# A graph layer: periods of 45 edge tiles, node tiles in 13 ticks, and counts taken from the one-hots in bfloat16

## The edit

The tiles of a period are now 14 dense and 31 gathered, 45 in all. There are 36 periods, 1157 ticks with a gathered or raw tile where there were 1185, two more dense batches, and 5 tiles behind the last period. The node tile's mixing moves from a TensorE matmul with a diagonal matrix to VectorE, which works on the sums before they are normalised; its steps take 13 ticks. The reduction of a chunk's one-hots on VectorE is gone: TensorE counts with one bfloat16 matmul for each tile, whose moving operand is the upper half of each float32 of the one-hots. The counts of the dense batch are spread in bfloat16 too.

```diff
-CHS = (6, 5) * 3
+CHS = (6, 5, 5) + (5,) * 3
...
-                start[t] = max(start[t], start[t - 2] + 17)
+                start[t] = max(start[t], start[t - 2] + 13)
...
+        hot_b = gh[:, 4 * CH * D:4 * CH * (D + WIN)].bitcast(BF16).rearrange(
+            "p (s c w k) -> p s c w k", s=4, c=CH, k=2)[:, :, :, :, 1]
+        ones_b = sb("ones_b", [P, P], BF16)
...
-            def mix(t, q):
-                pe.wait_ge(u_aT, t + 1)
-                nc.tensor.matmul(pY[q], aT[q], diag_a[:, :], start=True, stop=True).then_inc(u_y, 1)
...
             def begin_chunk(s):
-                pe.wait_ge(hot_ready, s + 1)
+                pe.wait_ge(hot_made, s + 1)
                 if s >= 2:
                     pe.wait_ge(sums_set, added["chunk", s - 2])
-                nc.tensor.matmul(psC[s % 2], ones[:, :], hot_sum[:, s % 4, :], start=True, stop=True)
+                n = chunk_tiles(s)
+                for k in range(n):
+                    nc.tensor.matmul(psC[s % 2], ones_b[:, :], hot_b[:, s % 4, k, :], start=k == 0, stop=k == n - 1)
...
-                nc.tensor.matmul(pD, d_sum[:, 0:D], spot[:, :], start=True, stop=True)
-                nc.tensor.matmul(pDc, d_sum[:, D:2 * D], spot[:, :], start=True, stop=True).then_inc(d_turned, 1)
+                nc.tensor.matmul(pD, d_sum[:, :], spot[:, :], start=True, stop=True)
+                nc.tensor.matmul(pDc, d_cnt[:, :], spot_b, start=True, stop=True).then_inc(d_turned, 1)
...
                         if o == 5:
                             turn_agg(t, q)
                         if o == 7:
-                            mix(t, q)
+                            turn_fx(t, q)
+                        if o == 9:
+                            hidden(t, q)
                         if o == 11:
-                            turn_fx(t, q)
-                        if o == 13:
-                            hidden(t, q)
-                        if o == 15:
                             project(t, q)
...
-            def ready_counts(s):
-                dve.wait_ge(hot_made, s + 1)
-                nc.vector.tensor_reduce(hot_sum[:, s % 4, :], hot[:, s % 4, 0:chunk_tiles(s), :].rearrange("p k w -> p w k"),
-                                        AX.X, ALU.add).then_inc(hot_ready, 1)
...
             def agg_norm(t, q, n):
+                dve.wait_ge(u_var, t + 1)
+                nc.vector.scalar_tensor_tensor(out=mixed[q], in0=pSum[q], scalar=mv2[:, q, 0:1], in1=by_agg,
+                                               op0=ALU.subtract, op1=ALU.mult).then_inc(u_part, 1)
...
             def weigh_h(t, q, n):
                 dve.wait_ge(u_h, t + 1)
-                nc.vector.tensor_tensor(hn[q], hn[q], diag_h[:, :], ALU.mult).then_inc(u_hw, 1)
+                nc.vector.tensor_tensor(hn[q], hn[q], by_h, ALU.mult).then_inc(u_hw, 1)
+                dve.wait_ge(u_hw, 2 * t + 1)
+                nc.vector.tensor_tensor(hn[q], hn[q], by_one, ALU.add).then_inc(u_hw, 1)
...
             def mix_stats(t, q, n):
-                dve.wait_ge(u_hw, t + 1)
-                dve.wait_ge(u_y, t + 1)
-                nc.vector.tensor_tensor(mixed[q], hn[q], pY[q], ALU.add).then_inc(u_mixed, 1)
+                dve.wait_ge(u_hw, 2 * t + 2)
+                dve.wait_ge(u_scale, t + 1)
+                dve.wait_ge(u_part, t + 1)
+                nc.vector.scalar_tensor_tensor(out=mixed[q], in0=mixed[q], scalar=small[:, q, 4:5], in1=hn[q],
+                                               op0=ALU.mult, op1=ALU.add).then_inc(u_mixed, 1)
```

More of the change, by code:

```diff
@@ L146, in gnn_kernel @@
             if t > 1:
-                start[t] = max(start[t], start[t - 2] + 17)
+                start[t] = max(start[t], start[t - 2] + 13)
     T_LAST = begins(NP)
-    free = [start[t] + 17 for t in range(done[NP - 1] - 2, done[NP - 1])]
+    free = [start[t] + 13 for t in range(done[NP - 1] - 2, done[NP - 1])]
     free = dict(zip((done[NP - 1] % 2, 1 - done[NP - 1] % 2), free)) | {2: T_LAST, 3: T_LAST}
@@ L158, in gnn_kernel @@
         start[t] = max(free[lane[t]], after[t], start[t - 1] + 2)
-        free[lane[t]] = start[t] + 17
-    TICKS_ALL = start[NT - 1] + 18
+        free[lane[t]] = start[t] + 13
+    TICKS_ALL = start[NT - 1] + 14
     before = [None] * NT
@@ L164, in gnn_kernel @@
         before[t] = max((i for i in range(t) if lane[i] == lane[t]), default=None)
-        assert before[t] is None or start[t] >= start[before[t]] + 17
+        assert before[t] is None or start[t] >= start[before[t]] + 13
         assert t == 0 or start[t] > start[t - 1]
     def nodes_at(p):
-        return [(t, p - start[t]) for t in range(NT) if 0 <= p - start[t] < 18]
+        return [(t, p - start[t]) for t in range(NT) if 0 <= p - start[t] < 14]
     def sums_after(t):
@@ L240, in gnn_kernel @@
         hot = part(gh, 4 * CH * D, 4, CH, WIN)
-        nodes = sb("nodes", [P, 4 * WIDTH + 18 * D])
+        nodes = sb("nodes", [P, 4 * WIDTH + 16 * D])
         both = nodes[:, 0:4 * WIDTH].rearrange("p (s k n) -> p s k n", s=2, k=2)
@@ L252, in lane_buffers @@
                 [part(blocks, (2 * i + q) * D, D) for q in range(2)]
-        xn, hn, mixed, z1, aT, z2, fT, hid, res = (lane_buffers(i) for i in range(9))
+        xn, hn, mixed, z1, aT, fT, hid, res = (lane_buffers(i) for i in range(8))
+        z2 = z1
         src_raw = part(gh, 0, EB, P).bitcast(I32)
@@ L271, in gnn_kernel @@
         rel = ones_hot[0:1, 0:ND + NS]
-        hot_sum = sb("hot_sum", [P, 4, WIN])
+        hot_b = gh[:, 4 * CH * D:4 * CH * (D + WIN)].bitcast(BF16).rearrange(
+            "p (s c w k) -> p s c w k", s=4, c=CH, k=2)[:, :, :, :, 1]
+        ones_b = sb("ones_b", [P, P], BF16)
         idx = sb("idx", [P, EB * P], I32)
@@ L298, in gnn_kernel @@
         vec = sb("vec", [P, 5])
-        vec2 = sb("vec2", [P, 2])
-        diag_h = sb("diag_h", [P, P])
-        diag_a = sb("diag_a", [P, P])
+        vec2 = sb("vec2", [P, 4])
+        spread3 = sb("spread3", [P, 3, P])
+        by_h, by_agg, by_one = (spread3[:, i, :] for i in range(3))
         st1 = sb("st1", [P, 2, BATCH, 6])
@@ L319, in gnn_kernel @@
         mv3 = sb("mv3", [P, 4, 2])
-        d_sum = sb("d_sum", [DCOL, 2 * D])
+        d_sum = sb("d_sum", [DCOL, D])
+        d_cnt = sb("d_cnt", [DCOL, D], BF16)
         spot = sb("spot", [DCOL, P])
+        spot_b = spot[:, :].bitcast(BF16).rearrange("p (n k) -> p n k", k=2)[:, :, 1]
         drow = e_h[0:1, :].bitcast(I32)
@@ L337, in gnn_kernel @@
         psD = ps[0:DCOL, 4, 0:3 * D + 1]
-        pSum, pY, pOut, pT = ([ps[:, bank, a:a + P] for bank in (5, 6, 2, 3)] for a in (0, 128, 256, 384))
+        pSum, pOut, pT = ([ps[:, bank, a:a + P] for bank in (5, 6, 2, 3)] for a in (0, 256, 384))
         pCnt = [ps[:, bank, 256:257] for bank in (5, 6, 2, 3)]
@@ L364, in gnn_kernel @@
         gathers_begun = sem("gathers_begun")
-        hot_made, hot_ready, chunk_used = sem("hot_made"), sem("hot_ready"), sem("chunk_used")
+        hot_made, chunk_used = sem("hot_made"), sem("chunk_used")
         sums_set = sem("sums_set")
@@ L372, in gnn_kernel @@
             sem(n) for n in ("u_h", "u_hw", "u_mixed", "u_shift", "u_shift2", "w_spread"))
-        u_sums = sem("u_sums")
-        u_raw, u_small, u_var, u_std, u_scale, u_z1, u_z1T, u_aT, u_y = (
-            sem(n) for n in ("u_raw", "u_small", "u_var", "u_std", "u_scale", "u_z1", "u_z1T", "u_aT", "u_y"))
+        u_sums, u_part = sem("u_sums"), sem("u_part")
+        u_raw, u_small, u_var, u_std, u_scale, u_z1, u_z1T, u_aT = (
+            sem(n) for n in ("u_raw", "u_small", "u_var", "u_std", "u_scale", "u_z1", "u_z1T", "u_aT"))
         u_var2, u_std2, u_scale2, u_z2, u_z2T, u_fT, u_hid, u_hids, u_o, u_res = (
@@ L612, in _ @@
             turn_edges(dst_f, dst_turned)
-            pe.wait_ge(diag_set, 2)
-            nc.tensor.matmul(ps[:, 7, P:2 * P], ones[:, :], diag_h[:, :], start=True, stop=True).then_inc(w_spread, 1)
+            pe.wait_ge(diag_set, 3)
+            nc.tensor.matmul(ps[:, 7, P:4 * P], ones[:, :], spread3[:, :, :].rearrange("p k d -> p (k d)"), start=True, stop=True).then_inc(w_spread, 1)
             pe.wait_ge(dst_set, 1)
@@ L640, in turn_agg, with turn_fx @@
                 nc.tensor.transpose(pT[q], z1[q], ident[:, :]).then_inc(u_z1T, 1)
-            def mix(t, q):
+            def turn_fx(t, q):
                 pe.wait_ge(u_aT, t + 1)
-                nc.tensor.matmul(pY[q], aT[q], diag_a[:, :], start=True, stop=True).then_inc(u_y, 1)
-            def turn_fx(t, q):
                 pe.wait_ge(u_z2, t + 1)
@@ L768, in one_node @@
                     sums(t, q, acc[:, q, 0:P], cnt[:, q, 0:P], earlier)
-                    for f in (turn_agg, mix, turn_fx, hidden, project):
+                    for f in (turn_agg, turn_fx, hidden, project):
                         f(t, q)
@@ L947, in _ @@
                     for t, o in nodes_at(p):
-                        if o == 5:
+                        if o == 2:
                             if lane[t] > 1:
@@ L959, in _ @@
```

(32 more changed lines are left out.)

## The program it belongs to

```python
h = relu(layernorm(x))
msg = relu(h[src] @ W1a.T) @ W1b.T
sums = segment_sum(msg, dst, n); cnt = segment_sum(ones, dst, n)
agg = layer_norm(sums / maximum(cnt, 1.0), ln1_g, ln1_b)
fx = layer_norm(h + (h - agg) * w, ln2_g, ln2_b)
out = x + relu(concat([fx, agg], 1) @ W2a.T) @ W2b.T
```

## Where the time went without the edit

| | before |
|---|---|
| time, median of 3 | 1545.25 us |
| the profiled execution: time, span | 1552.69 us, 1550.6 us |
| TensorE busy (matmul / weight load) | 91% / 69% |
| VectorE, ScalarE, GpSimd busy | 78%, 69%, 75% |
| mean granted TensorE clock | 0.953 |
| chain that ended last | GpSimd's gathers 57%, issue 19%, TensorE 13%, VectorE 8% |

### One profiled run, no edit

The page is one execution under the profiler, slowest core; times in us unless marked ns, Lnnn a source line. Parts: engine busy times, 40 slices in busy tenths (PEclk is TensorE's granted clock), DMA queues, the critical chain, the costliest instruction groups (busy, mean ns, idle before and its releaser), DMA issues.

```text
span 1550.6 us, 35594 instructions
## 1 busy us (share of the span) xinstructions
PE 1403.8 (91%) x9509; PEld 1064.4 (69%) x9509; DVE 1216.6 (78%) x4759; ACT 1070.5 (69%) x2625; POOL 1165.2 (75%) x1195
## 2 busy tenths in 40 slices
PE   3643899999999999999999999999999999999987
PEld 3632677777777677677767777677767777677655
DVE  5879788888888888788878888788878888787743
ACT  3926777777777777677767777777767777677623
POOL 7768777777777777777777777777777777777774
PEclk7965799999999999999999999999999999999995
DMA  8831122222222222222222222222222222222221
GB/s 215 221 92 43 45 56 67 63 62 61 62 64 60 63 64 63 60 64 64 62 60 63 63 62 64 56 64 64 63 59 65 62 64 63 60 64 62 62 66 40
DMA packets 97866, 107.64 MB, mean 69 GB/s; under 512 B 24710, under 2 KB 78714, under 8 KB 97674
## 3 DMA queue, kind: packets, MB, share of 16 engines
q0 software_dynamic: 37920, 77.74, 19.5%
q1 hardware_dynamic: 59754, 27.67, 6.4%
HBM read 92.50 MB, written 12.82 MB: 68 GB/s over the span
## 4 chain that ended last, share of the span: by engine, by line
POOL 57%; issue 19%; PE 13%; DVE 8%; ACT 1%; DMA 1%; DVEq 1%; SPq 0%; ACTq 0%; POOLq 0%
POOL gh L528 57%; PE ps L703 5%; PE ps L692 2%; PE ps L681 2%; PE ps L599 1%; DVE blocks L1165 1%; DVE ones_hot L1217 1%; DVE mem L1204 1%; DVE mem L1200 1%; ACT blocks L866 1%; PE ps L590 0%; DVE st L1136 0%; DVE hot_sum L1230 0%; DMA gh<-in_src_dram 0%; DVE gh L1224 0%
## 5 line engine op out<-in xcount | busy, mean ns | idle before, releaser
L528 POOL DMA_INDIRECT gh<-messages,idx x1121 | 1101.5, 983 | 346.1 <-issue 340.4
L866 ACT CAST blocks<-ps 128x396 f32 (+1 forms) x1428 | 720.7, 505 | 309.2 <-PE ps L692 215.3
L703 PE MATMUL ps<-mem,blocks 128*128 128x385 bf16 x3332 | 720.1, 327 | 0.0
L681 PEld LDWEIGHTS ps<-gh 128*128 128x128 f32 x2370 | 410.3, 196 | 116.5 <-DMA gh<-messages,idx 66.4
L692 PE MATMUL ps<-ones_hot 128*128 128x396 bf16 (+1 forms) x1428 | 439.3, 333 | 37.9 <-ACT blocks L866 20.3
L681 PE MATMUL ps<-gh 128*128 128x64 f32 x2370 | 427.0, 264 | 29.4 <-DMA gh<-messages,idx 26.8
L1217 DVE TENSOR_SCALAR ones_hot<-iota_r,key 128x396 bf16<-128x396 f16 (+1 forms) x1428 | 445.7, 331 | 0.8 <-issue 0.4
L703 PEld LDWEIGHTS ps<-mem,blocks 128*128 128x128 bf16 x3332 | 325.0, 98 | 166.7 <-issue 0.5
L692 PEld LDWEIGHTS ps<-ones_hot 128*128 128x128 bf16 x1428 | 161.1, 114 | 78.6 <-issue 35.5
L1230 DVE TENSOR_REDUCE hot_sum<-gh 128x64 f32<-128x384 f32 x215 | 160.0, 744 | 0.2
L1238 DVE TENSOR_TENSOR nodes<-nodes,ps 128x128 f32 x215 | 61.7, 287 | 104.7 <-PE ps L681 68.2
(11 more groups left out here) (199 smaller groups left out, 1566.5 us busy)
## 6 DMA issues: line engine op xcount, KB each, us to landing
gh<-messages,idx POOLq DMA_INDIRECT x1121, 3.0
nodes<-in_x_dram SPq DMA_DIRECT2D x95, 64.0 KB
out_dram<-nodes SPq DMA_DIRECT2D x95, 64.0 KB
mem<-in_x_dram SPq DMA_DIRECT2D x13, 448.0 KB
messages<-mem SPq DMA_DIRECT2D x12, 448.0 KB, 3.5
messages<-blocks SPq DMA_DIRECT2D x2, 448.0 KB, 3.0
mem<-in_x_dram,idx POOLq DMA_INDIRECT x54
gh<-in_src_dram SPq DMA_DIRECT2D x1, 768.0 KB
```

The costliest lines, as they stand in the source:

```text
L528: return nc.gpsimd.indirect_dma_start(out=gat[:, s % 4, k * D:(k + 1) * D], out_offset=None, in_=table, in_offset=bass.IndirectOffsetOnAxi ...
L681: last = nc.tensor.matmul(psS[s % 2], gat[:, s % 4, k * D:(k + 1) * D], hot[:, s % 4, k, :], start=k == 0, stop=k == n - 1)
L703: last = nc.tensor.matmul(psD, A[:, hi, 0:DCOL], parts[:, hi, 0:3 * D + 1], start=hi == 0, stop=hi == NT - 1)
L866: nc.scalar.copy(A[:, hi0:hi1, ds(at, DWIN)], psA[b % 2][:, 0:n].rearrange("p (i c) -> p i c", c=DWIN)).then_inc(taken, 1)
```

## A guess before measuring

GpSimd's gathers were taken to set the pace, with TensorE's period as long after the change. Gathers saved, stalls and tail: -35.6 + 9 + 5 = -21.6 us, giving 1524 us, range 1510 to 1549.

## Timing with the edit

Change in run time: +3.5%.

The changed kernel takes 1600.47 us (median of 4 runs, 1600.03 to 1602.25) beside 1546.57 us for the kernel before: ratio 1.035, 95% interval [1.033, 1.0371]. The forecast was 1524 us.

What follows compares the result with a forecast made beforehand.

Steps and rivals of the forecast that it cites:

- what paced the kernel before: In the periods: GpSimd sets the pace, one gather every 1.272 us, with no idle time waiting for buffers.
- TensorE's own work: TensorE's matmuls in a period: 35 us before, 36 or 37 with small stalls; near 36 to 37 us after.
- the new counting: On TensorE: 31 small bfloat16 matmuls a period at perhaps 0.06 us, against 1.0 us before, so +0.9 us.
- the mixing: On TensorE: the mixing matmuls leave, taking 0.8 us off each period.
- the way to a slower kernel that the forecast named: Counting loads cost 0.1 us or more, TensorE needs 38 us a period, kernel about 1558 us; chance of slower 0.12.
- the step from TensorE's work to the length of a period: TensorE's period is as long as GpSimd's new 36.8 us, losing 0.2 to 0.3 us in each of 36, about 9 us.
- ScalarE is hardly touched; neither is near its limit: VectorE trades six chunk reductions a period for two 128-wide passes a node tile; ScalarE barely changes; neither is near its limit.
- The tail: From the last gather to the end: five tiles follow, four node tiles are left together, 5 us more.

## Afterwards

### Why the prediction was wrong

**The main cause.** The changed kernel is slower because a period kept its length, 39.29 us after and 39.26 before, while there are 36 instead of 34. The added 79.4 us are set against 24.4 us less after the last period and 7.3 us less before the first. The period kept its length because TensorE now waits at its builds for ScalarE's copies, each of which frees one of the two accumulators of the builds. Between 400 and 1400 us 194 builds start late (over 0.27 us after the matmul before), each 0.14 to 0.15 us after the end of the copy that it needs, and 80 us are lost at them; in the kernel before it were 80 builds and 22 us. A large part of that comes from ScalarE's order: the square root of the mixed row's variance is listed ahead of the tick's copies, and VectorE finishes that variance in the same tick. With that one root moved behind the copies, every step kept in its tick, the kernel took 1567.7 us instead of 1600.5: 33 of the 54 us of loss came back. With the node steps spread over 17 ticks again it took 1558.6 us, and with both 1538.0 us, 10 us less than the kernel before beside it. The two gains overlap (62 us together, not 33 and 42), and how much of the 42 is the root's was not separated.

**Right: what paced the kernel before.** The forecast had GpSimd issue a gather every 1.27 us with nothing else to wait for. Moving ScalarE's root in the kernel before gained nothing (1554.3 us beside 1548.0), and the changed kernel's GpSimd, 112.6 us of 1000 waiting for buffers, shows what it looks like when it does not pace.

**Right: TensorE's own work.** The forecast was 36 to 37 us a period before and after. The sums of median pitches by line are 37.9 and 36.4 us, those by pairs of neighbouring lines 36.2 and 35.9, so it was in place or up to 1 us low for before and in place for after. The forecast let the new counting add 0.9 us to a period and the mixing take 0.8 off it; the new mixing and counting together took 1.3 us off it: with the new periods and 17 ticks in both, the old mixing and counting took 1604.6 us and the new 1558.6. The counting was put at 0.06 us a matmul, and slower at 0.1 or more; five of them in a row took 0.15 us, 0.03 each:

```profile
803.50 0.31 PE L683 MATMUL ps<-gh,ones_b 128*128 128x64 bf16 x5
803.65 0.41 PE L691 MATMUL ps<-gh 128*128 128x64 f32 x2
```

So the way to a slower kernel that the forecast named, a period of 38 us from the counting loads, was not the one that came.

The Trainium skill, Perfetto Trace Analysis, section Tensor Engine Instruction (MATMUL, LD_WEIGHTS), says that the profiler estimates a matmul's end rather than seeing it. In the trace an apply is listed at 0.327 us and the next starts 0.163 us later, so listed lengths overlap. TensorE's 89% busy therefore hides how much of a period is waiting; the pitches give it.

**Wrong: the step from TensorE's work to the length of a period.** The forecast added 0.2 to 0.3 us of stalls to GpSimd's 36.8 us, 9 us in all, because TensorE's work was just under GpSimd's. Measured are 39.29 us, 2.5 us over 36.8, or 90 us in 36 periods. This is the term that failed. TensorE's work was 1.4 us a period under GpSimd's pace before, by line medians, and with 36.4 beside 36.8 that room is 0.4 us (3.1 and about 0.9 by pairs of lines). There is less room to make up a stall. But thin room is not all of it, for the new node schedule made more stalls by itself: with the old 34 periods and everything else of the change TensorE's work was 36.8 us a period beside GpSimd's 39.3, a period took 40.6, and the kernel 1581.5 us. That stalls of one size cost nothing before and all of their length after is argued from these sums; no run shows it alone.

**Wrong: "ScalarE is hardly touched; neither is near its limit".** By its busy share that is so, 69% before and 70% after. But the change moved ScalarE's steps to other ticks, and each of its steps stands in one fixed order with the 42 copies of a period. Each copy frees one of only two accumulators. A wait of 0.95 us ahead of a 0.29 us root delayed the copy behind it, and the build waited 1.38 us. The forecast never asked in which tick each input is made. `mix_stats`, which makes the variance on VectorE, and `std_mix`, the root on ScalarE, share a tick in the old schedule as well, the node tile's tick 8. In the kernel before, with 33 ticks a period, the root waited 0.5 us at most between 400 and 1400 us. With 31 ticks a period the root of the third node tile falls on the tick of the batch's reduction, and with 17-tick node tiles it waited 1.33 us there and a build 1.52.

The Trainium skill, Trainium Architecture — The Big Picture, section Inside one NeuronCore, says that each engine runs its own instruction stream and that they meet only through semaphores. The trace shows the other side of it: in one stream, a wait for one node tile's variance holds up a copy that has nothing to do with that node tile.

**Wrong: that the one-hots are late.** It was not in the forecast, but was the first theory behind it: 96 us of 1000 are listed as waits of builds on VectorE's one-hots, so one-hots made a tick earlier should help. They changed nothing, 1599.4 us with 13 ticks and 1558.2 with 17. Moving the root, which touches no one-hot, took those listed waits from 96 to 70 us (53.2 of weight loads and 16.9 of matmuls). A build waits for two things, its one-hots and a free accumulator, and the profile named the wrong one: at all 194 late builds the one-hots had been done longer than the copy.

**The tail.** The forecast let it grow by 5 us from the last gather to the end. It is measured here from the last tile's matmul, a mark that both kernels have: from it to the end it is 15.6 us before and 22.9 after, 7.3 us more. From the last period's end on it is 24.4 us shorter, since 22 tiles less follow.

**What stays open.** With 17 ticks and the root moved a period is 37.43 us, 0.6 over GpSimd's 36.8, and the kernel 14 us over the forecast. ScalarE's copies are a candidate. A copy that waits for the one before it starts 0.69 us after it, 0.49 for the copy and 0.19 until the next begins, and 17 of the 47 us lost at late builds in that run stand behind a copy that had waited so; another 10 stand behind one that had waited for its own build. Nothing run here changes that.

### What to carry to other kernels

When the engine that sets the pace is made faster, ask how much room the next one has, in pitches and not in busy share; here it was 0.4 to 0.9 us of 36.8, and 2.5 us of stalls took its place. When steps of a chain are moved together in hand-written orders, check for every step in which tick its input is made, and put a step that may have to wait behind the work in its tick that others depend on: one root moved within its tick was worth 33 us here. Waits listed on a producer need not be that producer's fault where an instruction waits for two: set its start beside the end of each of the two. Here that puts all 80 us on ScalarE's copies, where the list puts 96 on VectorE's one-hots.

### What the runs showed of the hardware

Five bfloat16 matmuls of 64 columns, each with its own load of 128x128 weights, passed at 0.03 us each, below the 0.08 us of each of the two that the profile lists for a float32 matmul of 64 columns. The Trainium skill, TensorE: Matmul & The Clock Gate, section LDWEIGHTS (loading the stationary operand), puts a weight load at its columns over 1.2 in nanoseconds, 107 for 128 columns. The trace lists such a load at 97 ns, near that, but load and matmul together follow the last pair after 0.03 us, so for what a pair costs the measurement decides. The strided moving operand, every other bfloat16 of float32 data, is in that 0.03 us; no run has these matmuls without it. Two ScalarE copies of 384 or 396 columns from PSUM, the second waiting for the first, start 0.69 us apart, where another kind of instruction starts 0.39 us after a copy. A build held for its accumulator starts 0.14 to 0.15 us after the end of the copy that frees it.
